# A residual layer with a conditioned bias: the running sum of the mean term is kept in PSUM, and the last batch's sum and product are moved

## What was changed

The running sum over k goes to a PSUM tile, `ps_const`, enlarged by name to D (512) columns as it was by number; only the last of the four steps writes `w2x` in SBUF. The one addition of the two halves' sums (128x4) becomes four additions of 128x1, each with its own count of the semaphore. `mean_terms` of the last batch is called one tile later, behind the transpose back of tile 20. The products of its `mean_bias` stand at k = 1 of tile 2 of the seventh group, instead of k = 2. The conditioning product, which writes `ps_const` too, waits for the four steps of the first batch before it starts.

```diff
--- before.py
+++ after.py
@@ -133,7 +133,8 @@
 
         ps_xt = psum("ps_xt", [P, XT_BANKS, NL])
         ps_y = psum("ps_y", [P, Y_BANKS, NL])
-        ps_const = psum("ps_const", [P, NL])
+
+        ps_const = psum("ps_const", [P, D])
         ps_mean = psum("ps_mean", [P, NL])
 
         x0_landed = [sem(f"x0_landed{h}") for h in range(2)]
@@ -377,12 +378,16 @@
                 else:
                     dve.wait_ge(mean_done, b)
                     dve.wait_ge(w2x_step, NK * b)
-                nc.vector.tensor_tensor(bsum[:], xsum[:, H * b + 1], xsum[:, H * b + 2], ALU.add).then_inc(bsum_ready, 1)
-                dve.wait_ge(bsum_ready, b + 1)
-                nc.vector.tensor_scalar(w2x[:], w2[:, 0], bsum[:, 0:1], None, ALU.mult).then_inc(w2x_step, 1)
+                for k in range(NK):
+                    nc.vector.tensor_scalar(bsum[:, k:k + 1], xsum[:, H * b + 1, k:k + 1], xsum[:, H * b + 2, k:k + 1], None,
+                                            ALU.add).then_inc(bsum_ready, 1)
+                dve.wait_ge(bsum_ready, NK * b + 1)
+                nc.vector.tensor_scalar(ps_const[:], w2[:, 0], bsum[:, 0:1], None, ALU.mult).then_inc(w2x_step, 1)
                 for k in range(1, NK):
+                    dve.wait_ge(bsum_ready, NK * b + k + 1)
                     dve.wait_ge(w2x_step, NK * b + k)
-                    nc.vector.scalar_tensor_tensor(out=w2x[:], in0=w2[:, k], scalar=bsum[:, k:k + 1], in1=w2x[:],
+                    sums = w2x if k == NK - 1 else ps_const
+                    nc.vector.scalar_tensor_tensor(out=sums[:], in0=w2[:, k], scalar=bsum[:, k:k + 1], in1=ps_const[:],
                                                    op0=ALU.mult, op1=ALU.add).then_inc(w2x_step, 1)
 
             def last_rows(step, r, y, cols):
@@ -463,6 +468,8 @@
                     nc.vector.tensor_tensor(rows, rows, back[:, t], ALU.add).then_inc(late_added, 1)
                 if n == NK * (H + 1) - 1:
                     continue
+                if n == NK * (2 * H + 1):
+                    mean_terms(B - 1)
                 for _n in range(steps_of_x(n, 3)):
                     if n % NK == 0:
                         turn_x(n_x)
@@ -470,9 +477,6 @@
                         turn_x(n_x + 1)
                     x_low(n_x)
                     n_x += 1
-                if n == NK * (2 * H + 1) - 1:
-
-                    mean_terms(B - 1)
 
             dve.wait_ge(last_bias_landed, 16)
             dve.wait_ge(last_x_landed, 16 * NR)
@@ -507,7 +511,7 @@
 
             def tile(g, slot, t):
                 for k in range(NK):
-                    if g == LAST - 1 and t == 2 and k == 2:
+                    if g == LAST - 1 and t == 2 and k == 1:
 
                         pe.wait_ge(bias_ready, B - 1)
                         mean_bias(B - 1)
@@ -576,6 +580,8 @@
             def const_product():
 
                 pe.wait_ge(cond_spread, 1)
+
+                pe.wait_ge(w2x_step, NK)
                 pe.wait_ge(w3_landed, 16 * 2)
                 for r in range(2):
                     for k in range(CK):
```

## The computation

```python
x_mean = jnp.mean(x, axis=1, keepdims=True)                # one row of 512 for each batch
hidden = jnp.concatenate([cond, cond], axis=-1)            # 512
fused = jnp.concatenate([x, x_mean * ones_L, hidden[:, None, :] * ones_L], axis=-1)
out = x + relu(jnp.einsum('bld,do->blo', fused, W) + b)
```

## Baseline

| | |
|---|---|
| median of 3 runs | 102.56 us (102.51 to 103.73) |
| the profiled execution | 102.51 us, span 100.7 us |
| TensorE (PE) busy | 96.3 us, 96% of the span, 523 instructions |
| VectorE (DVE) busy | 82.3 us, 82%, 149 instructions |
| ScalarE (ACT) busy | 48.1 us, 48% |
| GpSimd (POOL) busy | 39.0 us, 39% |
| chain that ended last | PE 91%; DMA 3%; DVE 1%; ACT 1% |
| granted clock of TensorE | 0.998 |

### Its profile

One profiled execution on the slowest core, in us unless ns is written; L12 is line 12 of the kernel. 1 busy time (PEld: TensorE's weight loads), 2 busy tenths in 40 slices (PEclk: granted clock), 3 DMA queues, 4 the chain that ended last, 5 costly groups with the idle time before them and its releaser, 6 DMA issues.

```text
span 100.7 us, 1654 instructions
## 1 busy us (share of the span) xinstructions
PE 96.3 (96%) x523; PEld 78.3 (78%) x523; DVE 82.3 (82%) x149; ACT 48.1 (48%) x118; POOL 39.0 (39%) x35
## 2 busy tenths in 40 slices
PE   5989999999999999999999999999999999999980
PEld 2359999888888788688888886888888868888870
DVE  3183759999899999999999998999996959796670
ACT  3286336876607559988567202973844007310000
POOL 1049500000000000999866408388485088940000
PEclk9999999999999999999999999999999999999999
DMA  1999997999999999999999910970880870599993
GB/s 58 295 268 264 237 239 159 263 231 238 243 328 279 240 242 240 241 242 248 275 361 344 298 51 7 216 200 0 193 223 0 202 215 7 168 244 256 248 326 116
DMA packets 35504, 21.41 MB, mean 213 GB/s; under 512 B 2084, under 2 KB 33192, under 8 KB 35496
## 3 DMA queue, kind: packets, MB, share of 16 engines
q1 hardware_dynamic: 34424, 20.40, 82.7%
q10 hardware_dynamic: 1072, 0.92, 3.1%
HBM read 12.91 MB, written 8.39 MB: 212 GB/s over the span
## 4 chain that ended last, share of the span: by engine, by line
PE 91%; DMA 3%; DVE 1%; ACT 1%; ACTq 0%; issue 0%
PE ps_y L500 77%; PE ps_y L618 4%; PE ps_y L616 4%; PE ps_y L617 4%; DMA xa<-in_x_dram 3%; PE ps_mean L523 1%; PE ps_const L583 1%; DVE ps_xt L355 1%; ACT xh L278 0%; DVE w L490 0%; ACTq L163 0%; ACT w1h L271 0%; PE ps_y L639 0%
## 5 line engine op out<-in xcount | busy, mean ns | idle before, releaser
L250 POOL TENSOR_TENSOR xa<-xa,back 128x512 f32 (+1 forms) x26 | 33.5, 1308 | 44.3 <-DVE back L368 44.2
L500 PE MATMUL ps_y<-xh,w1h 128*128 128x512 f32 (+1 forms) x128 | 43.6, 367 | 0.3 <-ACT w1h L271 0.3
L500 PE MATMUL ps_y<-xl,w1h 128*128 128x512 f32 (+1 forms) x128 | 43.1, 363 | 0.0
L500 PE MATMUL ps_y<-xh,w1l 128*128 128x512 f32 (+1 forms) x128 | 42.9, 363 | 0.0
L278 ACT ACTIVATE xh<-ps_xt 128x512 fp32r<-128x512 f32 (+1 forms) x36 | 19.7, 549 | 19.1 <-DVE ps_xt L355 19.1
L355 DVE STREAM_TRANSPOSE ps_xt<-xa 128x512 f32<-128x512 f32 (+1 forms) x36 | 22.3, 641 | 5.5 <-DMA xa<-in_x_dram 5.0
L500 PEld LDWEIGHTS ps_y<-xh,w1h 128*128 128x128 f32 x128 | 22.7, 189 | 5.2 <-ACT xh L278 0.8
L500 PEld LDWEIGHTS ps_y<-xh,w1l 128*128 128x128 f32 x128 | 22.6, 189 | 3.8
L500 PEld LDWEIGHTS ps_y<-xl,w1h 128*128 128x128 f32 x128 | 22.7, 189 | 3.6
L361 DVE TENSOR_TENSOR xl<-ps_xt,xh 128x512 fp32r<-128x512 f32 (+1 forms) x36 | 22.2, 618 | 3.7 <-ACT xh L278 3.7
L298 ACT ACTIVATE relu_t<-ps_y,bias 128x512 f32<-128x512 f32 x18 | 12.1, 686 | 16.2 <-DVE bias L402 12.6
(11 more groups left out here) (39 smaller groups left out, 40.2 us busy)
## 6 DMA issues: line engine op xcount, KB each, us to landing
xa<-in_x_dram SPq DMA_DIRECT2D x62, 128.0 KB, 4.2
out_dram<-xa SPq DMA_DIRECT2D x28, 256.0 KB, 4.0
w<-in_L_cond_W_dram SPq DMA_DIRECT2D x4, 256.0 KB, 5.0
w<-in_L_cond_W_dram SPq DMA_DIRECT2D x2, 512.0 KB, 6.2
w<-in_x_dram SPq DMA_DIRECT2D x4, 256.0 KB, 5.0
out_dram<-w SPq DMA_DIRECT2D x3, 256.0 KB, 3.1
w<-in_L_cond_W_dram SPq DMA_DIRECT2D x8, 64.0 KB, 3.2
w<-in_L_cond_W_dram ACTq DMA_DIRECT2D x8, 64.0 KB, 3.4
```

Source lines behind the costliest of these rows:

```text
L250: nc.gpsimd.tensor_tensor(rows, rows, back[:, t], ALU.add).then_inc(added, 1)
L500: return nc.tensor.matmul(ps_y[:, t, ls], lhs, rhs, start=start, stop=stop, skip_group_check=True)
```

## Forecast, written ahead of the run

The prediction took TensorE to bound the kernel (91% of the chain that ended last), with VectorE's added work fitting its slack, so no terms changed the time: 102.6 us, no change, range 102.2 to 103.1 us.

## On the chip

Run time went up by 0.8%.

The changed kernel takes 103.53 us, median of 21 runs (103.18 to 104.39), where the kernel before takes 102.7 us in 21 runs beside it (102.3 to 103.73). The ratio is 1.008 with a 95% interval of 1.0057 to 1.0101: 0.8 us slower, clear of the noise, and above the range that was forecast. The profiled execution took 103.58 us, its span is 101.8 us. The granted clock of TensorE is 1.0 after and 0.998 before (the 2.4 GHz level), so the clock has no part in it.

A forecast was written before the change was run, and what follows sets the result against it.

The forecast's parts named there:

- That only a wait for VectorE can move the end: Whole kernel: TensorE's products are not made fewer, so only TensorE waiting for VectorE could change the end.
- TensorE never waited for the bias: Last batch: a bias ready 0.3 to 0.7 us earlier brings the last relus forward, but TensorE never waited for them.
- The extra work of a batch, taken as 0.25 us in the sum: VectorE, each batch: four additions add 0.1 to 0.45 us; the last batch's estimate used 0.25, with 0.4 either way.
- the multiply-adds: VectorE, 0.752 us each: reading one operand from PSUM moves a batch's chain 0 to 0.2 us either way.
- The room of 1.15 us in the third batch: Third batch: chain ended at 59.91 us, TensorE asked at 61.06; 1.15 us slack against at most 0.65 us added work.
- The room itself: Slack from chain end to TensorE's need: 1.15 us in the third batch; in the last, 1.89 falling to about 0.3.
- That a wait of 0 to 0.3 us is possible in the last batch: Last batch: chain ends near 81.03 us against a need at 81.36, so TensorE may wait 0 to 0.3 us.
- The conditioning product's new wait: First batches: they have more room, so the conditioning product's wait finds its sum done.
- PSUM steps slower by 0.5 us each: Strongest slower case: dependent PSUM steps hold TensorE 1 to 1.7 us in each of the last two batches; about 105 us.

## Looking back

### Why the prediction was wrong

The main cause: the change makes the sum over k on VectorE longer, by 0.77 us in the third batch (2.95 to 3.72 us) and by 0.71 us in the last (2.97 to 3.68 us), and TensorE, which takes its products in order, now waits for it twice, in these two batches. The profile lists 0.35 and 0.37 us of waiting, and each time the product starts 0.44 us later behind the large one in front of it; from its first large product to the last group TensorE takes 0.95 us more, and the kernel measured 0.8 us more (ratio 1.008). Shown from both sides: with one addition put back for the four (their three extra waits go with them), and all else of the change kept, both waits went and the ratio was 1.0008 (0.9983 to 1.0032); with all of the work kept, but TensorE asking 3 large products later in the third batch and in the last, the ratio was 1.0 (0.9977 to 1.0022). The two moves of the last batch are not the cause by themselves: with both undone and the rest kept the ratio was still 1.008 (1.005 to 1.011).

- **That only a wait for VectorE can move the end** was nearly right. TensorE was 91% of the chain that ended last and did not wait before. But a second path runs almost beside it: from the last batch's product over its bias, two transposes and two GpSimd additions to the stores of the last two transposed groups, issued 4.47 us behind the product. The prediction said that TensorE never waited for the bias, which is true, and took from it that its time is free, which is not (nor did it come earlier: the last batch's product stood 0.27 us later, 75.81 against 75.54 us behind the first large one). With both batches' products asked later, the last batch's 1.36 us later in front of the last k of its tile, TensorE waited nowhere for the sums and reached the last group only 0.15 us late, and the kernel still took 103.53 us, ratio 1.0083: the stores began 0.84 us late (80.85 against 80.01 us behind the first large product), the DMA engines were still 0.84 busy from 99 to 100 us (0.42 before), and the last store took 2.5 us to land instead of 2.0. With that one product 0.68 us earlier, and nothing else changed, it took 102.76 us, ratio 1.0. That the place of this product decides is shown; that it acts through the full DMA engines is read from these profiles and was not varied by itself.
- **The extra work of a batch, taken as 0.25 us in the sum**, is the term that was mis-sized; it measured 0.71 us in the last batch and 0.77 us in the third. The four additions of 128x1 take 0.45 us where the one took about 0.15 to 0.20, and the wait of its own in front of each step puts 0.06 us between two steps: with one addition back, the chain is 0.49 us shorter. The other 0.22 us are PSUM's. They are not the multiply-adds, for which the prediction had them (0.754 and 0.748 us after, 0.752 before), but the first step, one multiplication by a scalar, which went from 0.486 to 0.746 us. The Trainium skill, "VectorE: DVE Perf Modes", section "Why PSUM operands drop a tier", says that an operand in PSUM takes the two-port mode from a float32 instruction; the two lengths of the first step agree.
- **The room of 1.15 us in the third batch** was set against that batch's own work alone. What the first two batches add is not lost on the way: VectorE was busy 16.98 of the 17.70 us from 39.2 to 56.9 us, so it carries a delay along. From its first sums to its third it took 30.38 us before and 31.41 us after, and 31.41 us again in the three other profiles with the same sums. Its third sums began 0.59 us later behind TensorE's first large product (51.11 against 50.52 us), and 0.59 with 0.77 for the batch itself is 1.36 us, more than the room; the 0.77 us alone would just have fitted (the next point has the room at 0.85 us). The rest of the 1.03 us stood against a start of TensorE that was itself 0.41 us later in this execution. With the longer chain in the third and last batch alone, the third batch did not wait, and the ratio was 1.0012 (0.998 to 1.0044). This is the step that failed in kind.
- **The room itself was read 0.23 us too wide.** It was measured from the start of the instruction behind the chain (80.16 us), which VectorE begins before the last step has ended (77.92 + 2.33 = 80.25), and TensorE comes 0.14 us behind that end. In the third batch the product starts at 60.99 us, where 61.06 was taken, so that the room there was 60.99 - 60.00 - 0.14 = 0.85 us. By the right sizes the last batch gives 80.25 + 0.14 + 0.62 (one transpose first) + 0.71 = 81.72 us against a need at 81.30 (81.98 less three products of 0.227 us), a wait of 0.42 us; 0.44 was measured.
- **That a wait of 0 to 0.3 us is possible in the last batch** named one of the two right places and the right mechanism, with a size that was short (0.44 us). The range, 102.2 to 103.1 us, has room for that wait alone, and not for the third batch's too.
- **The conditioning product's new wait** cost nothing, as forecast: in the kernel after, the first batch's sums ended at 30.37 us (29.62 + 0.75) and the product started at 33.59.
- **PSUM steps slower by 0.5 us each**, the strongest way to the slower side, did not come: no step lost more than 0.26 us.

### What to carry to other kernels

Where an engine has hardly any idle time between two deadlines, room at the second deadline has to pay for nearly all work added since the start, not for that batch's alone (here 0.56 and 0.77 us were added in the first two batches, and the third began 1.03 us later, by VectorE's own time): add the increments up along the engine before they are set against the slack, and take the slack from the end of the last instruction plus the hand-over. Splitting one tiny instruction into four, each with its own semaphore count, costs more than the parts that it lets start sooner, when the four run one after another on the same engine anyway. And an engine that never waits does not make the other paths free: look at what the stores at the end are released by before a late result is called harmless.

### What the runs showed of the hardware that was not expected

- A 128x1 addition on VectorE comes every 0.11 us (four in 0.45 us), nearly what the 128x4 one takes as a whole (0.12 to 0.17 us, with the next instruction 0.15 to 0.20 us behind its start). A second semaphore wait in front of an instruction shows in the chain as a `DVEq` piece and costs about 0.06 us: the next step starts 0.85 us behind the one before it instead of 0.79, with the sum in PSUM; with it in SBUF and the wait it was 0.85 too.
- A `tensor_scalar` from SBUF to SBUF that starts 0.19 us behind a GpSimd addition took 1.38 us instead of 0.47, once, in the last batch of the kernel with the sum back in SBUF (103.57 us, ratio 1.0062). With its result in PSUM it took 0.74 to 0.76 us, beside such an addition and with none. Which is faster depends on what GpSimd does at that moment.
- Three large products, 0.68 us, in the place of TensorE's eight small ones for the last batch decided between ratios of 1.0083 and 1.0, with no wait of TensorE for the sums in either kernel.
